# Weights and blank rows loaded in pieces beside a scan, and a layer-norm chain with centring in matrix products

## The chip, the cores and the metric

The kernel runs on one core of a Trainium2 chip, in float32. The metric is the device time of one execution in microseconds (us). Engine names as in the profile: PE is TensorE (PEld its weight loads), DVE VectorE, ACT ScalarE, POOL GpSimd, SP the engine that here only issues DMAs.

## What is computed

The input x is (4, 128, 16, 16): four batches of 256 tokens with 128 channels. Two parts follow one another.

```
xn = layer_norm(x) * g + b                       # per token, over the 128 channels
chunks = four groups of 32 channels              # each goes through the same Mamba block
  x, z = in_proj(chunk); xc = silu(conv4(x)); dt = softplus(...); B, C = x_proj(xc)
  h = exp(dt*A) * h + (dt*xc) * B                # scan over 256 tokens, 64 channels x 16 states
  y = (sum_s h*C + xc*D) * silu(z); out = out_proj(y)
y = layer_norm(layer_norm_in + skip), then proj, + bias, + x        (residual 1)
t = layer_norm(residual 1)
logits = t @ router.T; top 2 of 16 experts, softmax weights
out = residual 1 + sum over the 2 experts of w * down(silu(gate(t)) * up(t))
```

## The kernel before

**Layout.** Channels lie on the 128 partitions, tokens on the free axis. Two halves (hb) of 512 tokens hold two batches each; a group gr (4 of them) is one batch with its 4 chunks, as 128 partitions x 512 columns. One matrix product in float32 shows as two passes of PE.

**Prologue** (0 to 45 us). First layer norm, in_proj, convolution, x_proj and dt for all groups.

**Scan** (45 to 190 us): 64 steps k = 16*gr + s. In step k: SP spreads row s of B over the partitions (`spread_b`, two DMAs of 128 KB into a ring of four buffers, each waiting until POOL has used the buffer); POOL multiplies it with dt*x (`scan_input`, L336); ACT makes exp(dt*A) (`decay`, L501); DVE scans 512 columns (L687) and multiplies h with C (`weigh`, L695), which PE has spread into PSUM (`spread_c`); PE adds hc to the sum of the group (`sum_state`). In eleven steps (`POOL_WEIGHS`) POOL does the weighing. Each engine takes its instructions in the order in which the functions stand in its block.

**Chain of a batch.** When a group's 16 steps are done, its chain follows: gate (`finish_group`), out_proj and skip (i = 1), mean and centring (2), square and variance (3), Ln and Exp for 1/std (4), scaling, projection (5), residual, mean and centring again (6), square and variance (7), 1/std (8), router product, transposes to token rows and top 2 (9), one-hot and weights (10), and after the second batch of a half the rank of each token in its expert's list (11, `place_rows`). The tables `CHAIN_PE`, `CHAIN_ACT` and `CHAIN_DVE` say in which step (counted from step 18 of each batch, that is k = 18 + 16 b + key) an engine does which i. Batches 0 to 2 run beside the scan of the next group, the last one beside the experts, with the same tables counted in tiles.

**Experts** (190 to 293 us): 46 tiles (23 a half) of up to 128 token rows, sorted by expert. POOL sends the token rows to HBM by indirect DMA (`send`, L354), SP loads them back sorted (`load_rows`), and each tile goes through transpose (L974), gate and up, tanh, products, transpose (L992), down (L1000), and an indirect DMA back (`give_back`, L361). The rows of HBM have to be blank beforehand: two DMAs from rows[1] (L229). The expert weights, 6 MB, are three DMAs (L221, L223). All five stand in SP's queue between the load of x and `b_rows`, the write of B to HBM from which `spread_b` reads.

## Time and profile before

| what | value |
|---|---|
| median of 3 timed runs | 311.18 us (311.09 to 312.38) |
| the profiled execution itself | 309.32 us, its span 307.6 us |
| mean granted clock of PE | 0.911 of full |
| busy | PE 84%, DVE 63%, POOL 57%, ACT 55% of the span |
| DMA | 36.27 MB, most of it by SP's queue |

The span runs from the first to the last instruction; 1.7 us of the profiled execution lie outside it. All rows below are of this one execution.

### The profile page before, as it was taken

To read this page: it belongs to the slowest core of one execution; us is meant where nothing else is said; L and a number is where in the kernel's file an instruction comes from. 1 tells how busy PE (TensorE), PEld (TensorE's weight loads), DVE (VectorE), ACT (ScalarE), POOL (GpSimd) and SP (SyncE) were. 2 spreads that over 40 slices of the span, in tenths; PEclk is the share of its full clock that TensorE was granted. 3 is DMA by queue.
4 is the path that set the end of the run, shared out by engine and by line. 5 is a ranking of instruction groups with operands and counts; after the bars stand their busy time and mean duration, and the time that the engine had idled before them with its cause. 6 is when DMAs were issued, how large, how long until landed. Compare 5 with 4: busy or idle time off the path is not lost.

```text
span 307.6 us, 3789 instructions
## 1 busy us (share of the span) xinstructions
PE 258.3 (84%) x908; PEld 127.8 (42%) x908; DVE 194.7 (63%) x354; ACT 168.8 (55%) x355; POOL 176.4 (57%) x183
## 2 busy tenths in 40 slices
PE   8669605996899989999959997888798989999985
PEld 5532102221233333333523333255485656567653
DVE  0674718877879999688885998344347434445411
ACT  2679838653347635367332553278846656665630
POOL 8500039778898868598288980023235777553550
PEclk9999655999599985999958999899989999999999
DMA  7999936323343453244315345000000281311113
GB/s 247 348 305 234 204 121 202 132 67 111 128 139 126 129 159 111 79 144 140 94 59 150 127 139 140 0 20 18 26 28 30 70 241 51 113 34 64 42 45 102
DMA packets 32917, 36.27 MB, mean 118 GB/s; under 512 B 3489, under 2 KB 22433, under 8 KB 32897
## 3 DMA queue, kind: packets, MB, share of 16 engines
q1 hardware_dynamic: 30768, 31.56, 36.0%
q0 software_dynamic: 1984, 4.08, 4.0%
q10 hardware_dynamic: 144, 0.38, 0.4%
q8 instruction: 9, 0.15, 0.2%
q14 instruction: 12, 0.09, 0.1%
HBM read 28.09 MB, written 7.93 MB: 117 GB/s over the span
## 4 chain that ended last, share of the span: by engine, by line
PE 45%; DVE 10%; POOL 5%; issue 4%; ACT 4%; DMA 3%; DVEq 0%; POOLq 0%; ACTq 0%
PE bank L827 32%; DVE h L687 5%; PE bank L1000 5%; PE bank L992 2%; POOL rows_in L354 2%; DVE hc L695 2%; POOL u L336 2%; PE bank L974 1%; PE bank L1011 1%; PE bank L894 1%; PE bank L954 1%; DMA rows<-rows_in 1%; DMA got<-rows_out 1%; PE bank L950 1%; ACT L529 1%
## 5 line engine op out<-in xcount | busy, mean ns | idle before, releaser
L336 POOL TENSOR_TENSOR u<-dtx,Bs 128x512 f32<-128x512 f32 x64 | 80.8, 1280 | 20.0 <-DVE h L687 13.6
L687 DVE TENSOR_TENSOR_SCAN h<-bank,u 128x512 f32<-128x512 f32 x64 | 77.3, 1214 | 13.9 <-POOL u L336 7.7
L501 ACT ACTIVATE bank<-dt,cst,A 128x510 f32<-128x510 f32 x64 | 49.8, 778 | 61.9 <-DVE h L687 61.3
L827 PE MATMUL bank<-hc,ident 128*128 128x512 f32 x128 | 80.7, 718 | 1.4 <-DVE hc L695 0.9
L361 POOL DMA_INDIRECT rows_out<-rows x46 | 44.0, 956 | 56.1 <-ACT rows L579 52.4
L827 PE MATMUL bank<-BC,sel 64*128 64x512 f32 x64 | 35.0, 547 | 27.4 <-DVE hc L695 27.3
L827 PE MATMUL bank<-Wgu,xt 128*128 x92 | 51.0, 637 | 3.2 <-ACT xt L561 1.3
L796 DVE SCALAR_TENSOR_TENSOR th<-th,bank 128x256 f32<-128x256 f32 x46 | 19.3, 420 | 42.2 <-ACT th L567 42.2
L827 PEld LDWEIGHTS bank<-BC,sel 64*128 64x128 f32 x64 | 12.8, 200 | 73.8 <-DVE hc L695 59.5
L567 ACT ACTIVATE th<-bank,cst 128x256 f32<-128x256 f32 x46 | 21.8, 474 | 33.2 <-PE bank L827 33.1
L695 DVE TENSOR_TENSOR hc<-h,bank 128x512 f32<-128x512 f32 x53 | 34.9, 661 | 1.9 <-PE bank L827 1.9
L827 PEld LDWEIGHTS bank<-hc,ident 128*128 128x128 f32 x128 | 22.1, 211 | 22.0 <-issue 17.1
L1000 PE MATMUL bank<-Wd,hidt 128*128 x184 | 28.9, 280 | 1.0 <-ACT rows L579 1.0
L1000 PEld LDWEIGHTS bank<-Wd,hidt 128*128 128x128 f32 x184 | 24.6, 194 | 1.7 <-issue 1.6
L354 POOL DMA_INDIRECT rows_in<-tok,place x16 | 15.9, 993 | 13.1 <-DVE place L728 9.9
L330 POOL TENSOR_TENSOR dtx<-dt,xc 128x512 f32<-128x512 f32 x4 | 5.1, 1265 | 31.5 <-DVE dt L662 25.6
L992 PEld LDWEIGHTS bank<-ident,hid 128*128 128x128 f32 x92 | 13.0, 143 | 24.3 <-issue 22.6
L803 DVE TENSOR_TENSOR hid<-th,bank 128x256 f32<-128x256 f32 x46 | 19.3, 421 | 1.6
L579 ACT ACTIVATE rows<-bank,rows 128x128 f32<-128x128 f32 x46 | 16.9, 368 | 2.5 <-PE bank L1000 2.4
L992 PE MATMUL bank<-ident,hid 128*128 128x128 f32 x92 | 17.9, 276 | 0.3 <-ACT hidt L574 0.3
L827 PEld LDWEIGHTS bank<-Wgu,xt 128*128 128x128 f32 x92 | 14.0, 192 | 9.4 <-issue 8.3
L574 ACT ACTIVATE hidt<-bank 128x256 f32<-128x256 f32 x46 | 17.3, 377 | 0.3 <-PE bank L992 0.3
(136 smaller groups left out, 303.0 us busy)
## 6 DMA issues: line engine op xcount, KB each, us to landing
Bs<-b_rows SPq DMA_DIRECT2D x128, 128.0 KB, 3.0
rows_in<-rows SPq DMA_DIRECT2D x2, 1495.0 KB, 19.5
Wgu<-gate_w SPq DMA_DIRECT2D x1, 2048.0 KB, 10.4
Wgu<-up_w SPq DMA_DIRECT2D x1, 2048.0 KB, 15.9
rows<-rows_in SPq DMA_DIRECT2D x4, 390.0 KB, 5.5
...
rows_out<-rows POOLq DMA_INDIRECT x46, 2.2
```

Source lines behind the costliest of these rows:

```text
L336: g.tensor_tensor(u[:, k % 3], dtx[:, k // NS, :], Bs[:, k % RING_B], ALU.mult).then_inc(S["u_r"], 1)
L354: g.indirect_dma_start(out=rows_in[hb], out_offset=bass.IndirectOffsetOnAxis(ap=place[:, hb, c:c + 1], axis=0), in_=tok[:, hb, j, b, :], i ...
L361: g.indirect_dma_start(out=rows_out[hb], out_offset=bass.IndirectOffsetOnAxis(ap=slot, axis=0), in_=rows[hb][:, i, 0:C], in_offset=None).t ...
L501: a.activation(inner[0], inner[1], ACT.Exp, scale=A[:, s:s + 1], bias=zero).then_inc(S["dA_r"], 1)
L567: a.activation(th[:, n % 2, :], bank[GATE_UP[n % 2]][:, 0:F], ACT.Tanh, scale=0.5, bias=zero)\
L687: v.tensor_tensor_scan(h[:, k % 3], bank[DECAY[k % 2]][:], u[:, k % 3], 0.0, ALU.mult, ALU.add)\
L695: v.tensor_tensor(hc[:, k % 3], h[:, k % 3], bank[c_bank(k)][:], ALU.mult).then_inc(S["hc_r"], 1)
L796: v.scalar_tensor_tensor(th[:, n % 2, :], th[:, n % 2, :], 1.0, bank[GATE_UP[n % 2]][:, 0:F], ALU.add, ALU.mult)\
L803: v.tensor_tensor(hid[:, n % 3, :], th[:, n % 2, :], bank[GATE_UP[n % 2]][:, F:2 * F], ALU.mult)\
L827: return t.matmul(o, w, r, start=start, stop=stop).then_inc(S[name], 1)
L992: o = t.transpose(bank[TURN_HIDDEN][:, f * P:(f + 1) * P], hid[:, n % 3, f * P:(f + 1) * P], ident[:])
L1000: o = t.matmul(bank[DOWN][:, 0:P], hidt[:, n % 2, f * P:(f + 1) * P], Wd[:, bass.ds(e * (FH * C) + f * C, C)], start=f == 0, stop=f == FH - 1)
```

## The change

Two things at once. **Loads in pieces:** the three weight DMAs and the two blank-row DMAs leave the head of SP's queue. Eight pieces of blank rows (260 to 455 KB) follow `spread_b` of steps 4 to 11, and 48 pieces of weights (128 KB each) that of steps 12 to 59. **The chain:** out_proj, skip and centring become one sum of three products with centred matrices; the second centring is a product with `cen` = I - 1/128; the second 1/std is taken per token (two columns) and is applied when logits and token rows leave PSUM; counts and ranks come out of one accumulation of five products instead of sixteen; `own_tiles` becomes a step of its own; the last batch has tables of its own; half 1 is sent before tile 6 instead of 10. The diff without declarations, renamed arguments and semaphore names:

```diff
-SEND_TILE = 10
+SEND_TILE = 6
...
-CHAIN_PE = {1: 1, 2: 2, 4: 3, 6: 5, 7: 6, 9: 7, 11: 9, 13: 11}
-CHAIN_ACT = {3: 3, 5: 4, 8: 7, 10: 8, 12: 9}
-CHAIN_DVE = {0: 0, 1: 1, 2: 2, 5: 4, 6: 5, 7: 6, 10: 8, 11: 9, 12: 10, 13: 11}
+CHAIN_PE = {1: 1, 3: 3, 5: 5, 6: 6, 7: 7, 12: 11}
+CHAIN_ACT = {3: 3, 4: 4, 7: 6, 9: 8, 11: 9}
+CHAIN_DVE = {0: 0, 4: 4, 5: 5, 9: 9, 11: 10, 13: 11, 14: 12}
+LAST_PE = {1: 1, 2: 3, 4: 5, 5: 6, 6: 7, 8: 11}
+LAST_ACT = {1: 3, 2: 4, 5: 6, 6: 8, 7: 9}
+LAST_DVE = {0: 0, 2: 4, 4: 5, 6: 9, 7: 10, 8: 11, 9: 12}
...
-            for w, (src, name) in enumerate(((gate_w, "wg_in"), (up_w, "wu_in"))):
-                sp.dma_start(Wgu[:].rearrange("p (e w f) -> p w e f", w=2, f=F)[:, w],
-                             src.rearrange("e h f -> h e f")).then_inc(S[name], 16)
-            sp.dma_start(Wd[:].rearrange("p (e f h) -> p e f h", f=FH, h=C),
-                         down_w.rearrange("e (f p) h -> p e f h", p=P)).then_inc(S["wd_in"], 16)
-
-
-            sp.wait_ge(S["blank_r"], 1)
-            for hb in range(HALVES):
-                sp.dma_start(rows_in[hb].rearrange("(i p) c -> p i c", p=P), rows[1][:]).then_inc(S["blank_d"], 16)
+            def blank_rows(hb, i):
+                if hb + i == 0:
+                    sp.wait_ge(S["blank_r"], 1)
+                a, b = LOADS[i]
+                sp.dma_start(rows_in[hb][a * P:b * P].rearrange("(i p) c -> p i c", p=P), rows[1][:, a:b]).then_inc(S["blank_d"], 16)
+            def load_weights(e, w):
+                if w < 2:
+                    at = (2 * e + w) * F
+                    sp.dma_start(Wgu[:, at:at + F], (gate_w, up_w)[w][e]).then_inc(S[("wg_in", "wu_in")[w]], 16)
+                else:
+                    sp.dma_start(Wd[:, e * FH * C:(e + 1) * FH * C].rearrange("p (f h) -> p f h", h=C),
+                                 down_w[e].rearrange("(f p) h -> p f h", p=P)).then_inc(S["wd_in"], 16)
...
+                if k - 4 in range(HALVES * len(LOADS)):
+                    blank_rows(*divmod(k - 4, len(LOADS)))
+                if k - 12 in range(3 * E):
+                    load_weights(*divmod(k - 12, 3))
...
+            g.tensor_scalar(cen[:], ident[:], -1.0 / C, None, ALU.add).then_inc(S["ce_r"], 1)
+            pool.wait_ge(S["ce_r"], 1)
+            g.tensor_scalar(skip_c[:], cen[:], p("skip"), None, ALU.mult).then_inc(S["sc_r"], 1)
...
+            pool.wait_ge(S["om_r"], 2)
+            for q in range(PAIRS):
+                g.tensor_scalar(out_c[:, q, DI * q:DI * q + DI], p("out"), out_m[:], None, ALU.add).then_inc(S["oc_r"], 1)
+                g.tensor_scalar(out_c[:, q, DI * (1 - q):DI * (1 - q) + DI], ones[:, 0:DI], out_m[:], None, ALU.mult)\
+                    .then_inc(S["oc_r"], 1)
...
+                    act.wait_ge(S["c1_r"], b + 1)
+                    a.activation(sq[:, hb, cs], CHAIN[0], ACT.Square, bias=zero).then_inc(S["sq_r"], 1)
...
-                    inverse_std(hb, cs, HALVES + 2 * b, CHAIN[0], eps)
-                if i == 7:
-                    square(hb, cs, HALVES + 2 * b + 1)
+                    inverse_std(sq[:, hb, cs], HALVES + 2 * b, CHAIN[1], eps, sq[:, hb, cs])
+                if i == 6:
+                    act.wait_ge(S["c2_r"], b + 1)
+                    a.activation(xm[:, hb, cs], CHAIN[0], ACT.Copy).then_inc(S["x2_r"], 1)
+                    act.wait_ge(S["x2_r"], b + 1)
+                    a.activation(sq[:, hb, cs], xm[:, hb, cs], ACT.Square, bias=zero).then_inc(S["sq_r"], 1)
                 if i == 8:
-                    inverse_std(hb, cs, HALVES + 2 * b + 1, CHAIN[1], eps)
+                    rb = rs[:, PB * b:PB * (b + 1)]
+                    inverse_std(rb, HALVES + 2 * b + 1, CHAIN[1][:, PB * E:PB * E + PB], eps, rb)
...
-                    for j in range(TOP):
-                        a.activation(tok[:, hb, j, bl[0]:bl[-1] + 1, 0:C], CHAIN[1].rearrange("p (b c) -> p b c", c=C), ACT.Copy)\
-                            .then_inc(S["tok_r"], 1)
+                    for i, at in enumerate(bl):
+                        for j in range(TOP):
+                            a.activation(tok[:, hb, j, at, 0:C], CHAIN[0][:, i * P:(i + 1) * P], ACT.Copy,
+                                         scale=rs[:, PB * b + i:PB * b + i + 1]).then_inc(S["tok_r"], 1)
...
+            v.tensor_reduce(out_m[:], p("out"), AX.X, ALU.add).then_inc(S["om_r"], 1)
+            dve.wait_ge(S["om_r"], 1)
+            v.tensor_scalar(out_m[:], out_m[:], -1.0 / C, None, ALU.mult).then_inc(S["om_r"], 1)
...
-                    dve.wait_ge(S["op_r"], PAIRS * (b + 1))
-                    v.scalar_tensor_tensor(chk[:, hb, cs], chk[:, hb, cs], p("skip"), CHAIN[0], ALU.mult, ALU.add)\
-                        .then_inc(S["y2_r"], 1)
-                if i == 2:
-                    centre(hb, cs, HALVES + 2 * b, CHAIN[1], chk[:, hb, cs])
                 if i == 4:
-                    scale(hb, cs, HALVES + 2 * b, CHAIN[0])
+                    scale(hb, cs, HALVES + 2 * b, CHAIN[0], sq[:, hb, cs])
...
-                if i == 6:
-                    centre(hb, cs, HALVES + 2 * b + 1, CHAIN[0], X[:, hb, cs])
-                if i == 8:
-                    scale(hb, cs, HALVES + 2 * b + 1, CHAIN[1], "tn_r")
...
-                    dve.wait_ge(S["lg_r"], b + 1)
                     dve.wait_ge(S["tok_p"], b + 1)
-                    v.tensor_copy(L[hb][:, bs].rearrange("p b e -> p (b e)"), CHAIN[0][:, 0:PB * E]).then_inc(S["L_r"], 1)
+                    dve.wait_ge(S["rstd_r"], HALVES + 2 * b + 2)
+                    v.tensor_tensor(L[hb][:, bs], CHAIN[1][:, 0:PB * E].rearrange("p (b e) -> p b e", e=E),
+                                    rs[:, PB * b:PB * (b + 1)].rearrange("p (b o) -> p b o", o=1).broadcast_to([P, PB, E]),
+                                    ALU.mult).then_inc(S["L_r"], 1)
...
+                    if b % PAIRS == PAIRS - 1:
+                        dve.wait_ge(S["eq_r"], TOP * (b + 1))
+                        v.tensor_tensor(chosen[hb].rearrange("p (b e) -> p b e", e=E), oh[hb][:, 0], oh[hb][:, 1], ALU.add)\
+                            .then_inc(S["ch_r"], 1)
...
+                if i == 12 and b % PAIRS == PAIRS - 1:
+                    own_tiles(hb)
...
-                        pe.wait_ge(S["tok_r"], TOP * b)
+                        pe.wait_ge(S["tok_r"], TOP * PB * b)
+                    pe.wait_ge(S["sc_r"], 1)
+                    pe.wait_ge(S["oc_r"], 2 * PAIRS)
+                    t.matmul(CHAIN[0], skip_c[:], chk[:, hb, cs], start=True, stop=False)
                     for q in range(PAIRS):
-                        mm(CHAIN[0][64 * q:64 * q + 64], p("out"), y[:, b, q * T:(q + 1) * T], "op_r")
-                if i == 2:
-                    pe.wait_ge(S["y2_r"], b + 1)
-                    mean(CHAIN[1], chk[:, hb, cs])
+                        o = t.matmul(CHAIN[0], out_c[:, q], y[:, b, q * T:(q + 1) * T], start=False, stop=q == PAIRS - 1)
+                    o.then_inc(S["c1_r"], 1)
...
-                    variance(hb, cs, HALVES + 2 * b, CHAIN[0], mean_w[:])
+                    variance(hb, cs, HALVES + 2 * b, CHAIN[1], mean_w[:])
...
-                    mean(CHAIN[0], X[:, hb, cs])
+                    mm(CHAIN[0], cen[:], X[:, hb, cs], "c2_r")
                 if i == 7:
-                    variance(hb, cs, HALVES + 2 * b + 1, CHAIN[1], mean_w[:])
-                if i == 9:
-                    pe.wait_ge(S["tn_r"], b + 1)
+                    pe.wait_ge(S["x2_r"], b + 1)
                     for j, at in enumerate(blocks(b)):
-                        o = t.matmul(CHAIN[0][:, j * E:(j + 1) * E], tn[:, hb, at * P:(at + 1) * P], p("router"),
+                        t.matmul(CHAIN[1][:, j * E:(j + 1) * E], xm[:, hb, at * P:(at + 1) * P], p("router"), start=True, stop=True)
+                    for j, at in enumerate(blocks(b)):
+                        o = t.transpose(CHAIN[0][:, j * P:(j + 1) * P], xm[:, hb, at * P:(at + 1) * P], ident[:])
+                    o.then_inc(S["tok_p"], 1)
+                    pe.wait_ge(S["sq_r"], HALVES + 2 * b + 2)
+                    for j, at in enumerate(blocks(b)):
+                        o = t.matmul(CHAIN[1][:, PB * E + j:PB * E + j + 1], sq[:, hb, at * P:(at + 1) * P], mean_w[:, 0:1],
                                      start=True, stop=True)
-                    o.then_inc(S["lg_r"], 1)
-                    for j, at in enumerate(blocks(b)):
-                        o = t.transpose(CHAIN[1][:, j * P:(j + 1) * P], tn[:, hb, at * P:(at + 1) * P], ident[:])
-                    o.then_inc(S["tok_p"], 1)
+                    o.then_inc(S["var_r"], 1)
...
-                    pe.wait_ge(S["eq_r"], TOP * PAIRS * (hb + 1))
-                    pe.wait_ge(S["tok_r"], TOP * (b + 1))
-                    rank = bank[5][:, 64:64 + BLK * E]
-                    for j in range(TOP):
-                        t.matmul(rank, earlier[:], chosen[hb][:, j], start=j == 0, stop=False)
-                        for d in range(1, BLK):
-                            t.matmul(rank, ones[:], choice[:, hb, j, (BLK - 1 - d) * E:(2 * BLK - 1 - d) * E], start=False,
-                                     stop=j == TOP - 1 and d == BLK - 1)
-                    for j in range(TOP):
-                        for b in range(BLK):
-                            o = t.matmul(bank[5][:, 128:128 + E], ones[:], oh[hb][:, j, b], start=j == 0 and b == 0,
-                                         stop=j == TOP - 1 and b == BLK - 1)
+                    pe.wait_ge(S["ch_r"], hb + 1)
+                    pe.wait_ge(S["tok_r"], TOP * PB * (b + 1))
+                    at = 64
+                    for d in range(1, BLK + 1):
+                        o = t.matmul(bank[5][:, at:at + (BLK + 1) * E], ones[:],
+                                     choice[:, hb, (BLK - d) * E:(2 * BLK + 1 - d) * E], start=d == 1, stop=False)
+                    o = t.matmul(bank[5][:, at:at + BLK * E], earlier[:], chosen[hb], start=False, stop=True)
...
-                pe.wait_ge(S[name], 16)
+                pe.wait_ge(S[name], 16 * E)
...
```

## Rows read from the trace of the kernel before

**Rows 1.** Stretches: length, busy us of PE, PEld, DVE, ACT, POOL; PE clock; DMA share; GB/s.

```profile
85.87:119.41 33.54, 30.32 (x68) 11.52 (x69) 31.11 (x48) 18.79 (x31) 27.59 (x23) 0.89 0.43 131
119.41:158.00 38.59, 33.78 (x103) 15.12 (x102) 32.81 (x60) 18.71 (x30) 26.29 (x22) 0.90 0.36 109
158.00:188.97 30.97, 28.00 (x65) 10.51 (x65) 26.70 (x46) 15.12 (x23) 24.07 (x21) 0.91 0.50 150
196.00:249.50 53.50, 47.70 (x238) 30.41 (x239) 24.93 (x75) 33.56 (x97) 22.14 (x24) 0.97 0.16 45
251.00:278.00 27.00, 26.73 (x136) 16.87 (x135) 12.62 (x30) 17.98 (x60) 17.12 (x19) 1.00 0.24 74
```

**Rows 2.** Timeline, the scan's start: start us, us, engine line, what, [idle before <-releaser].

```profile
37.81 1.26 POOL L330 TENSOR_TENSOR dtx<-dt,xc 128x512 f32<-128x512 f32 x1 [25.55 <-DVE dt L662]
39.85 1.48 ACT L501 ACTIVATE bank<-dt,cst,A 128x510 f32<-128x510 f32 x2
43.97 1.26 POOL L336 TENSOR_TENSOR u<-dtx,Bs 128x512 f32<-128x512 f32 x1 [4.90 <-DMA Bs<-b_rows]
45.33 1.22 DVE L687 TENSOR_TENSOR_SCAN h<-bank,u 128x512 f32<-128x512 f32 x1 [7.46 <-POOL u L336]
```

**Rows 3.** Timeline of DVE: the scans of steps 4 and 12.

```profile
51.97 1.21 DVE L687 TENSOR_TENSOR_SCAN h<-bank,u 128x512 f32<-128x512 f32 x1
70.83 1.22 DVE L687 TENSOR_TENSOR_SCAN h<-bank,u 128x512 f32<-128x512 f32 x1 [0.66 <-ACT bank L501]
```

**Rows 4.** SP's queue in the timeline: an issue that takes long waits for room.

```profile
12.30 14.75 SPq L229 DMA_DIRECT2D rows_in<-rows  x2
27.10 7.13 SPq L235 DMA_DIRECT2D b_rows<-rows  x1
```

**Rows 5.** DMA issues of the page: KB each, median us from issue to landing.

```profile
Bs<-b_rows SPq DMA_DIRECT2D x128, 128.0 KB, 3.0
rows_in<-rows SPq DMA_DIRECT2D x2, 1495.0 KB, 19.5
```

**Rows 6.** Busy time by stretch, columns as in rows 1.

```profile
30.00:32.00 2.00, 1.65 (x4) 0.30 (x2) 0.66 (x1) 1.99 (x4) 0.00 (x0) 1.00 1.25 192
44.00:46.00 2.00, 0.00 (x0) 0.00 (x0) 0.67 (x1) 0.00 (x0) 1.77 (x2) 0.50 0.58 196
```

**Rows 7.** Groups in 44 to 192 us: busy us, mean ns of one, idle before.

```profile
L742 DVE SCALAR_TENSOR_TENSOR chk<-chk,par,bank 128x256 f32<-128x256 f32 x3 | 1.4, 481 | 6.6 <-PE bank L827 6.6
L605 DVE TENSOR_TENSOR xm<-xm,bank 128x256 f32<-128x256 f32 x6 | 2.5, 416 | 0.8 <-ACT bank L412 0.8
L827 PE MATMUL bank<-X,mean_w 128*128 128x256 f32 x6 | 1.8, 379 | 0.0
L543 ACT ACTIVATE tok<-bank 128x256 f32<-128x256 f32 x6 | 2.0, 382 | 1.5 <-DVE chk L760 1.5
```

**Rows 8.** Timeline beside the rank products of half 0.

```profile
148.31 0.41 PE L948 MATMUL bank<-choice,earlier 128*128 128x64 f32 x2 [0.18 <-issue]
149.38 1.21 DVE L687 TENSOR_TENSOR_SCAN h<-bank,u 128x512 f32<-128x512 f32 x1
150.12 1.91 PE L954 MATMUL bank<-choice,ones 128*128 128x16 f32 x16
155.07 1.22 DVE L687 TENSOR_TENSOR_SCAN h<-bank,u 128x512 f32<-128x512 f32 x1
```

**Rows 9.** Timeline: two small DVE operations beside a POOL operation.

```profile
112.25 2.19 DVE L771 TENSOR_TENSOR choice<-iota_e,topi 128x32 f32<-128x32 f32 x2
113.12 1.27 POOL L344 TENSOR_TENSOR hc<-h,Cs 128x512 f32<-128x512 f32 x1
```

**Rows 10.** Timeline beside the experts: tanh of tiles 4 and 5.

```profile
204.47 0.47 ACT L567 ACTIVATE th<-bank,cst 128x256 f32<-128x256 f32 x1 [0.99 <-PE bank L827]
209.27 0.47 ACT L567 ACTIVATE th<-bank,cst 128x256 f32<-128x256 f32 x1
```

**Rows 11.** The chain that ended last, in order of time: transpose of half 1's first tile.

```profile
247.42 0.34 PE bank L974
```

More of the change, by code:

```diff
@@ L167, in build @@
         L = [chk[:, hb, 0:BLK * E].rearrange("p (b e) -> p b e", e=E) for hb in range(HALVES)]
-        chosen = [choice[:, hb, :, (BLK - 1) * E:] for hb in range(HALVES)]
-        oh = [chosen[hb].rearrange("p j (b e) -> p j b e", e=E) for hb in range(HALVES)]
+        oh = [chk[:, hb, BLK * E:3 * BLK * E].rearrange("p (j b e) -> p j b e", j=TOP, e=E) for hb in range(HALVES)]
+        chosen = [choice[:, hb, BLK * E:] for hb in range(HALVES)]
         over = route[:, 0:E * BLK].rearrange("p (e k) -> p e k", k=BLK)
@@ L406, in square, with inverse_std @@
                 a.activation(sq[:, hb, cs], xm[:, hb, cs], ACT.Square, bias=zero).then_inc(S["sq_r"], 1)
-            def inverse_std(hb, cs, n, var, bias):
+            def inverse_std(tmp, n, var, bias, rstd):
                 act.wait_ge(S["var_r"], n + 1)
-                a.activation(sq[:, hb, cs], var, ACT.Ln, bias=bias).then_inc(S["ln_r"], 1)
+                a.activation(tmp, var, ACT.Ln, bias=bias).then_inc(S["ln_r"], 1)
                 act.wait_ge(S["ln_r"], n + 1)
-                a.activation(var, sq[:, hb, cs], ACT.Exp, scale=-0.5, bias=zero).then_inc(S["rstd_r"], 1)
+                a.activation(rstd, tmp, ACT.Exp, scale=-0.5, bias=zero).then_inc(S["rstd_r"], 1)
             for hb in range(HALVES):
@@ L585, in _ @@
                     copy_turned(n + 1)
-                if n in CHAIN_ACT:
-                    chain(BATCH - 1, CHAIN_ACT[n])
+                if n in LAST_ACT:
+                    chain(BATCH - 1, LAST_ACT[n])
                 if n < MOE_SLOTS:
@@ L728, in place_rows, with own_tiles @@
                 v.tensor_copy(place[:, hb, :], place_f).then_inc(S["place_r"], 1)
+            def own_tiles(hb):
+                v.tensor_tensor(within[:], ends.rearrange("p (o e) -> p o e", o=1).broadcast_to([P, TILES, E]), iota_t[:],
+                                ALU.is_le).then_inc(S["in_r"], 1)
                 dve.wait_ge(S["in_r"], hb + 1)
@@ L812, in _ @@
             for n in range(MOE_SLOTS):
-                if n in CHAIN_DVE:
-                    chain(BATCH - 1, CHAIN_DVE[n])
+                if n in LAST_DVE:
+                    chain(BATCH - 1, LAST_DVE[n])
                 gate(n)
@@ L1023, in _ @@
                     turn(n + 1)
-                if n in CHAIN_PE:
-                    chain(BATCH - 1, CHAIN_PE[n])
+                if n in LAST_PE:
+                    chain(BATCH - 1, LAST_PE[n])
                 if n < MOE_SLOTS:
```

32 lines of the change are left out of this document (16 added, 16 removed).

## The prediction

> **What bounds the kernel now.** I read the stretches first, then the timeline where two scan steps lie far apart, then what ended the waits. The time falls into three parts. (1) A gap ahead of the scan: POOL has dt*x ready at 39.07 us (37.81 + 1.26) and then stands idle 4.9 us for the spread B, and the first scan starts at 45.33 [rows 2]. SP's queue shows why: the blank rows took 14.75 us to issue and `b_rows` behind them another 7.13 [rows 4]. (2) The scan: PE is busy 90, 88 and 90% and DVE 93, 85 and 86% of the three stretches with a chain beside them, POOL 82, 68 and 78%, ACT only 56, 48 and 49% [rows 1]. No single engine is the limit; DVE and PE take turns. The large holes are at the chain: 5.69 us from scan to scan where PE did the rank products, against some 2 elsewhere [rows 8]. (3) The experts are bound by PE: 26.73 of 27.00 us busy; a tile is nine passes, so 136 passes are 15.1 tiles of 1.79 us [rows 1]. From 196 to 249.5 us there are 23 tiles, 41.2 us at that pace, in 53.5 us: 12.3 us go to the last batch's chain and to the wait for half 1.
>
> **The sum**, against the profiled 309.32 us.
>
> *Start of the scan, -4.6.* With weights and blanks gone from the head of the queue, `b_rows` goes out when its data is ready and B is there long before 39 us. A spread takes 3.0 us to land [rows 5], `b_rows` is a smaller DMA, so both fit between about 25 us and 39. u(0) then runs from 39.1 to 40.4. Next late is ACT: its two decays begin at 39.85 [rows 2], the first ends at 40.6. So the first scan starts at 40.7 instead of 45.33. The extra operations in this part (two small ones on DVE, six on POOL) cost nothing: POOL stands idle 25.55 us ahead of dtx [rows 2]. If that cover were gone, six operations no larger than half a dtx would be under 4 us.
>
> *Blank rows beside steps 4 to 11, +1.7.* The pieces together are 2 x 1495 KB = 3.06 MB [rows 5]; while only blanks ran, the queue moved 192 GB/s [rows 6], so 15.9 us. The spreads of a step are 0.262 MB; with them alone the engines were busy 0.58 at 196 GB/s [rows 6], so 0.78 us a step at full share, 6.2 for eight. That is 22.1 us of transfers, where steps 4 to 12 took 18.9 us (51.97 to 70.83) [rows 3]: 3.2 short. The ring gives a lead: a spread may start three steps ahead of its use, 3 x 1.7 us, less 3.0 to land and 0.6 for the second issue, 1.5 us. What is left is 1.7. Bounds: 0 if the slower steps behind swallow it, 4 if the lead is used up at every piece.
>
> *Weight pieces, 0.* 128 KB is half of a step's spreads, under 0.5 us of transfer, and the share in the three stretches is 0.36 to 0.50 [rows 1]; it rises to about 0.7. SP issues three DMAs a step in place of two. Bounds 0 and +1.
>
> *DVE in three chains beside the scan, -3.5.* Gone per batch: skip addition (L742) 0.48 [rows 7], two centrings and one scaling at 0.42 (L605's price), 1.7 us, 5.2 for three batches. The skip addition also stopped DVE for PE's out_proj: 6.6 us in three times [rows 7]. That is not all a gain, as PE was behind then too. As DVE is busy 85 to 93%, I take two thirds of 5.2; the bounds are 0 and 5.2 plus half of the 6.6, 8.5.
>
> *PE in these chains, +0.7.* A 256-column product costs 1.8 / 3 = 0.6 us [rows 7]. Three full ones replace two of half width, +0.6 to +1.2; one mean product goes, -0.6; the second variance (0.6) becomes two one-column products, four passes at 1.91 / 16 = 0.12 [rows 8], 0.5. I take +0.5 per batch, 1.5 for three, half of it on the path. Bounds 0 and 1.8.
>
> *Ranks of half 0, -2.5.* Before, PE was on them from 148.31 to 152.03, 3.7 us for 32 passes, and both the next C and DVE's `place_rows` wait for that [rows 8]. Ten passes at 0.12 are 1.2. `own_tiles` moves 1.2 us of DVE work one step later; it stays on DVE, so nothing is booked.
>
> *ACT, +0.5.* More per batch: one copy of 256 columns and four half-size token copies in place of two full ones (0.38 each [rows 7]; a half one at most that, so +0.8 at most), less for Ln and Exp on two columns. About +0.9 on an engine half idle, which hides it; where the next decay is late it shows. Bounds 0 and 3. Two waits move into the same step as what they wait for (PE's variance product behind ACT's square in steps 3 and 7 of the chain). Behind them on PE stands the spread of C for the step after next, so a wait under a step's slack costs nothing. Bounds 0 and 0.5 each, 3 in all.
>
> *Experts, -2.6.* Two pairs of table loads stay: tanh of tile 5 comes 4.80 us after that of tile 4, 3.0 over the pace [rows 10], twice. Ranks -2.5 as above. Half 1's first transpose came at 247.42, at the end of the chain through sends and loads [rows 11]; tables that end four tiles earlier, and the sends before tile 6, remove that wait, about 1 us. DVE -0.4, PE +0.5, token copies on ACT next to a table load +0.8. The eight sends now stand ahead of `give_back` 6 on POOL; the rows given back are not read until tile 38, so that is covered. Bounds -0.5 and -4.5.
>
> Sum: -4.6 + 1.7 - 3.5 + 0.7 - 2.5 + 0.5 - 2.6 = -10.3, so 299.0 us for an execution like the profiled one. That one was 1.9 us under the median of the runs shown, so the median comes to **300.9 us**.
>
> **Rivals.**
>
> *A. The blanks hold up the scan for their whole length.* The spread of a step stands behind a piece in the same queue, and a scan step can't begin without it. For it: `b_rows` behind the blanks took 7.13 us to issue alone [rows 4]. If no piece is covered, 15.9 us stand in place of my 1.7, and the median is 315. It decides from the point where the spreads land 10.3 us late over the eight steps. Against it: the ring's lead and steps of 2.4 us near step 12. Chance 0.06. The Trainium skill (DMA: Bandwidth & Descriptors, Queues, rings and completion order) says that on each DMA engine the descriptors of a ring are consumed in ring order, which speaks against putting large pieces ahead of small urgent ones; the trace agrees in the slow issue of `b_rows`.
>
> *B. PE's clock.* The granted clock is 0.89, 0.90 and 0.91 in the three stretches [rows 1]; PE is granted either 2.4 or 1.2 GHz, so 22, 20 and 18% of them, 20.7 us, ran at 1.2 GHz. PE had been partly idle ahead of such times: at 44 to 46 us it stood still at 0.50 [rows 6]. A chain with fewer stops of DVE could keep PE busier, or the waits of the first steps on B could stretch them. Half as much again at the low level, 10 us in which PE does half its work, is up to +5: 306. Half as much less gives 296. Chance of a loss of this size 0.12, inside the range.
>
> *C. POOL holds up small DVE operations.* Two one-hot comparisons of 32 columns took 2.19 us in one batch, ending with a POOL product that began at 113.12 and took 1.27 [rows 9]. The change adds one such operation per half and moves others about. If each of five meets a POOL product, 1.3 us each, 6.5 in all: 307. Chance 0.08. The Trainium skill (SBUF — State Buffer, SBUF: two separate sides) says that DVE with two SBUF inputs and GpSimd exclude each other for a whole instruction; the trace agrees here, with both ends at 114.4 us.
>
> *D. More than booked.* DVE no longer stops for out_proj, and all of 8.5 us shows: 295.5, and with the best ends of the other terms 292. Chance 0.10.
>
> *E. Nearly nothing.* Only the start is gained, and blanks (4), ACT and the same-step waits (3) use it up: 310 to 312. Chance 0.05.
>
> **From this to the numbers.** Forecast with its bounds 0.59, B 0.12, C 0.08, D 0.10, E 0.05, A 0.06. The range 293.5 to 307.5 holds the forecast, B, C and half of D. About 0.5% is what a measurement of this kernel can tell from no change (309.6 to 312.7): faster 0.87, same 0.05, slower 0.08 (A, and a bad end of E).
>
> **What would show it.** Right: first scan near 40.7 us; POOL's waits for Bs in steps 5 to 12 of 0 to 4 us in sum; the step with the ranks near 3 us; DVE's three waits ahead of L742 gone with nothing like them; tile 22 to 23 without a wait. Wrong: waits for Bs beyond 10 us, a clock under 0.85 between 45 and 185 us, PE waiting for ACT in the chain, or a scan part no shorter than before apart from its start.

## The result and the profile after

The changed kernel takes 300.32 us (median of four executions, 299.74 to 303.0) where the kernel before takes 311.13 on the same chip: ratio 0.9705 [0.9648, 0.9762]. A second series on another chip gave 303.53 us against 313.18, 0.9671 [0.9625, 0.9718]. The forecast was 300.9. The total came out; its parts did not. The profiled execution is 300.14 us against 309.32, its span 298.1 against 307.6. The stretches between the marks that both kernels share:

| stretch | before, us | after, us | change | forecast |
|---|---|---|---|---|
| span's start to first scan | 45.33 | 40.72 | -4.6 | -4.6 |
| scan of step 0 to step 12 | 25.5 | 27.8 | +2.3 | +1.7 |
| step 12 to the last scan | 118.1 | 118.8 | +0.7 | -4.8 |
| last scan to the end | 118.6 | 110.8 | -7.8 | -2.6 |
| sum | | | -9.4 | -10.3 |

Read this way the scan kept none of the 4.8 us that its four terms (DVE -3.5, PE +0.7, ranks -2.5, ACT +0.5) gave it, and the experts gained three times what they were booked. The two misses have opposite signs and nearly the same size.

One of the prediction's own signs of being wrong is there: the scan part, from the first scan to the last, is not shorter than before but longer (146.6 us against 143.6; 149.0 in the second series).

The page of the kernel after: instructions and busy times.

```profile
span 298.1 us, 3777 instructions
PE 254.5 (85%) x872; PEld 127.0 (43%) x872; DVE 194.2 (65%) x342; ACT 168.6 (57%) x367; POOL 180.1 (60%) x189
```

The start of the scan, in the timeline of the kernel after (start us, us, engine line, what, [idle before <-releaser]), against [rows 2].

```profile
38.01 1.26 POOL L355 TENSOR_TENSOR dtx<-dt,xc 128x512 f32<-128x512 f32 x1 [22.63 <-DVE dt L696]
39.21 1.48 ACT L526 ACTIVATE bank<-dt,cst,A 128x510 f32<-128x510 f32 x2
39.35 6.17 POOL L361 TENSOR_TENSOR u<-dtx,Bs 128x512 f32<-128x512 f32 x5
40.72 2.44 DVE L721 TENSOR_TENSOR_SCAN h<-bank,u 128x512 f32<-128x512 f32 x2 [2.65 <-ACT bank L526]
...
47.78 1.27 POOL L361 TENSOR_TENSOR u<-dtx,Bs 128x512 f32<-128x512 f32 x1 [2.27 <-DMA Bs<-b_rows]
```

POOL goes from dtx to u without the 4.90 us for B, the next late is ACT's first decay, and the scan starts at 40.72, as worked out. From 47.78 on POOL waits for B again, now behind the blank pieces. How late the old order was varies: with all five loads at the head, the first scan came at 45.33 us in the profile before, and at 47.6 and 47.7 in two later kernels that keep them there (chain alone, ranks alone). The loads in pieces start it at 40.4 to 42.0 in every profile. So the early start is worth 4.6 us against this one execution, and up to 7 against the others.

Busy time by stretch, kernel after: length, busy us of PE, PEld, DVE, ACT, POOL; PE clock; DMA share; GB/s. The first two are steps 0 to 12 and 12 to 63; the other five are the stretches of [rows 1].

```profile
40.72:68.54 27.82, 21.12 (x35) 6.85 (x36) 21.12 (x24) 16.76 (x24) 21.11 (x17) 0.77 1.01 228
68.54:187.34 118.80, 103.45 (x234) 41.62 (x234) 102.34 (x154) 56.97 (x99) 90.80 (x74) 0.87 0.61 177
...
83.59:115.02 31.43, 26.89 (x68) 10.80 (x66) 28.06 (x44) 17.71 (x32) 26.28 (x22) 0.95 0.63 192
115.02:159.10 44.08, 39.82 (x91) 16.56 (x90) 36.86 (x57) 18.91 (x34) 30.85 (x25) 0.85 0.58 172
159.10:187.34 28.24, 24.21 (x59) 10.45 (x58) 25.59 (x43) 15.09 (x26) 21.19 (x18) 0.88 0.62 169
193.88:240.19 46.31, 42.60 (x216) 27.14 (x215) 23.82 (x72) 34.12 (x99) 23.11 (x24) 1.00 0.22 67
241.00:268.00 27.00, 26.67 (x136) 16.77 (x135) 12.48 (x31) 17.86 (x60) 16.58 (x18) 1.00 0.20 63
```

The DMA share is 1.01 in steps 0 to 12. Groups 1 and 3 became shorter (33.5 to 31.4, 31.0 to 28.2), group 2 longer (38.6 to 44.1). From the tanh of tile 0 to that of tile 22, 52.3 became 46.3; the pace of the experts behind is unchanged (26.73 and 26.67 us busy in 27.00).

### The profile page after: what moved, and what is told of

Its sections match the earlier page's. It is cut to its first block and busy times, and to the rows that moved or that the text cites. A ratio compares the mean times of both kernels' runs of the same rounds, so it can differ in the third digit from the quotient of the medians.

```text
span 298.1 us, 3777 instructions
## 1 busy us (share of the span) xinstructions
PE 254.5 (85%) x872; PEld 127.0 (43%) x872; DVE 194.2 (65%) x342; ACT 168.6 (57%) x367; POOL 180.1 (60%) x189
## 3 DMA queue, kind: packets, MB, share of 16 engines
q1 hardware_dynamic: 34656, 31.56, 38.6%
## 5 line engine op out<-in xcount | busy, mean ns | idle before, releaser
L361 POOL TENSOR_TENSOR u<-dtx,Bs 128x512 f32<-128x512 f32 x64 | 80.8, 1275 | 21.9 <-DMA Bs<-b_rows 11.2
L721 DVE TENSOR_TENSOR_SCAN h<-bank,u 128x512 f32<-128x512 f32 x64 | 77.3, 1215 | 13.9 <-ACT bank L526 9.5
L386 POOL DMA_INDIRECT rows_out<-rows x46 | 44.1, 960 | 51.1 <-ACT rows L610 46.5
L861 PE MATMUL bank<-Wgu,xt 128*128 x92 | 50.4, 630 | 1.1 <-ACT xt L592 0.7
L861 PEld LDWEIGHTS bank<-hc,ident 128*128 128x128 f32 x128 | 21.8, 210 | 24.8 <-issue 16.9
L355 POOL TENSOR_TENSOR dtx<-dt,xc 128x512 f32<-128x512 f32 x4 | 5.1, 1264 | 25.7 <-DVE dt L696 22.6
L837 DVE TENSOR_TENSOR hid<-th,bank 128x256 f32<-128x256 f32 x46 | 19.3, 420 | 1.6
L861 PEld LDWEIGHTS bank<-Wgu,xt 128*128 128x128 f32 x92 | 13.9, 188 | 6.9 <-issue 5.6
```

What stands on the lines that cost most here:

```text
L361: g.tensor_tensor(u[:, k % 3], dtx[:, k // NS, :], Bs[:, k % RING_B], ALU.mult).then_inc(S["u_r"], 1)
L386: g.indirect_dma_start(out=rows_out[hb], out_offset=bass.IndirectOffsetOnAxis(ap=slot, axis=0), in_=rows[hb][:, i, 0:C], in_offset=None).t ...
L721: v.tensor_tensor_scan(h[:, k % 3], bank[DECAY[k % 2]][:], u[:, k % 3], 0.0, ALU.mult, ALU.add)\
L837: v.tensor_tensor(hid[:, n % 3, :], th[:, n % 2, :], bank[GATE_UP[n % 2]][:, F:2 * F], ALU.mult)\
L861: return t.matmul(o, w, r, start=start, stop=stop).then_inc(S[name], 1)
```

## The experiments

All ratios are to the kernel before on the same chip and in the same series (medians 311.13 for the result, then 313.3, 313.18 and 313.51 us). Stretches are read in one profiled execution each, and two executions of the same kernel differ there: steps 0 to 12 of the changed kernel took 27.8 and 30.2 us, its last part 110.8 and 113.0. In the table each cell is the length and, behind the stroke, how much of it PE was granted 1.2 GHz (from the granted clock of the stretch; the rest is 2.4 GHz).

| kernel | ratio | steps 0-12 | 12-34 | 34-50 | 50-63 | last scan to end |
|---|---|---|---|---|---|---|
| before | 1 | 25.5 / 8.9 | 48.6 / 14.0 | 38.5 / 7.8 | 31.1 / 5.6 | 118.6 |
| after | 0.9705 | 27.8 / 12.8 | 46.5 / 10.3 | 44.1 / 13.6 | 28.3 / 6.8 | 110.8 |
| after, again | 0.9671 | 30.2 / 21.6 | 48.3 / 12.5 | 43.0 / 14.8 | 27.4 / 3.4 | 113.0 |
| loads alone | 0.9892 | 29.5 / 19.3 | 46.7 / 9.1 | 42.3 / 11.6 | 31.3 / 6.1 | 118.9 |
| chain alone | 0.9621 | 25.0 / 8.3 | 44.6 / 6.8 | 39.8 / 5.5 | 27.0 / 3.2 | 113.3 |
| blanks first | 0.9485 | 25.6 / 9.4 | 46.5 / 11.5 | 41.7 / 12.4 | 28.7 / 6.8 | 111.0 |
| owners late | 0.9640 | 29.8 / 19.6 | 46.4 / 8.9 | 36.8 / 2.7 | 30.4 / 9.9 | 114.4 |
| blanks first, owners late | 0.9520 | 25.7 / 10.2 | 46.0 / 10.3 | 36.8 / 6.1 | 30.4 / 6.5 | 113.0 |
| warm gap | 0.9692 | 30.0 / 12.9 | 47.6 / 10.1 | 44.6 / 13.9 | 27.0 / 3.2 | 113.2 |
| weights in pairs | 0.9666 | 30.2 / 20.0 | 47.0 / 12.8 | 44.6 / 13.9 | 27.1 / 3.2 | 112.8 |
| old pace at the end | 0.9853 | 30.2 / 19.7 | 47.0 / 13.1 | 44.2 / 16.9 | 27.0 / 3.1 | 119.1 |
| ranks alone | 0.9887 | 26.2 / 11.2 | 48.6 / 9.0 | 38.9 / 8.1 | 30.0 / 3.4 | 114.7 |
| loads in free time | 0.941 | 25.7 / 10.1 | 45.0 / 12.8 | 39.6 / 8.8 | 30.4 / 5.7 | 111.5 |

**The two halves.** The loads in pieces on the kernel before, and the new chain with the five old DMAs at the head of the queue.

```diff
-            for w, (src, name) in enumerate(((gate_w, "wg_in"), (up_w, "wu_in"))):
...
-            sp.wait_ge(S["blank_r"], 1)
-            for hb in range(HALVES):
...
+                if k - 4 in range(HALVES * len(LOADS)):
+                    blank_rows(*divmod(k - 4, len(LOADS)))
+                if k - 12 in range(3 * E):
+                    load_weights(*divmod(k - 12, 3))
```

> The kernel before with only the loads in pieces beside the scan; the chain is the old one. Theory (terms add up): the first scan starts near 40.7 us instead of 45.3, waits of u for Bs in steps 5 to 12 give back 2.6 us of it, the rest stays: 2 us faster than before, 0.993 of it. Rival (the pieces disturb the chain or PE's clock as well): no change or slower than before, although the scan starts early.

> The kernel after with the weights and blank rows at the head of SP's queue again; the chain is the new one. Theory (terms add up): the first scan starts at 45.3 us again, the scan is as long as before (143 to 145 us from first to last start), the expert part from the last scan's start on is some 6 us or more shorter than the 118.6 us of before: 6 to 8 us faster than before, 0.975 to 0.98. Rival (the gain of the experts came from an earlier clock phase): the expert part is over 115 us long again.

Loads alone: 310.66 us, 0.9892 [0.9823, 0.996]. Chain alone: 300.85 us, 0.9621 [0.9565, 0.9676]. The chain is worth 3.8%, and steps 12 to 63 fall with it from 118.1 to 111.4 us, more than the 4.8 booked. The loads are worth 1.1% alone and, on top of the chain, nothing: 0.9671 and 0.9705 stand no lower than 0.9621. In the profiles, the 4.8 us of the scan were gained in the kernel with the chain alone and not in the one with the loads as well (118.8 us behind step 12); where they went is read below. The start of chain alone is late, at 47.69, because POOL waited 7.16 us for B where it waited 4.90 before [rows 2]:

```profile
46.32 4.93 POOL L353 TENSOR_TENSOR u<-dtx,Bs 128x512 f32<-128x512 f32 x4 [7.16 <-DMA Bs<-b_rows]
```

Every kernel of the table with blank pieces beside steps 4 to 11 takes 27.8 to 30.2 us for steps 0 to 12 (29.5 to 30.2 in six of seven), every other one 25.0 to 26.2.

**Where the blank rows stand.** Both blank DMAs whole, right behind the load of x; everything else as changed.

```diff
+            sp.wait_ge(S["blank_r"], 1)
+            for hb in range(HALVES):
+                sp.dma_start(rows_in[hb].rearrange("(i p) c -> p i c", p=P), rows[1][:]).then_inc(S["blank_d"], 16)
 ...
-                if k - 4 in range(HALVES * len(LOADS)):
-                    blank_rows(*divmod(k - 4, len(LOADS)))
```

> The kernel after, but both blank-row transfers (16 us of transfer) stand right behind the load of x; only the weights stay in pieces beside the scan. Theory (pieces of blanks ahead of Bs in one queue cost the scan 2.6 us in steps 4 to 12): b_rows waits a few us behind the blanks, yet the first scan stays at 40.7 us, u no longer waits for Bs in steps 5 to 12, and 2 to 3 us are gained on the kernel after: about 298. Rival (PE at 1.2 GHz behind its idle time makes the 4.07 us hole between steps 4 and 5): that hole stays and under 1 us is gained.

297.2 us, 0.9485 [0.9409, 0.9561], the fastest of the kernels with one edit. Steps 0 to 12, and 12 to 63, of this kernel:

```profile
40.40:66.00 25.60, 19.66 (x35) 6.55 (x36) 21.05 (x25) 16.80 (x24) 21.12 (x18) 0.82 0.43 138
66.00:182.90 116.90, 104.47 (x234) 41.66 (x233) 102.23 (x154) 56.88 (x99) 90.46 (x74) 0.87 0.63 178
```

The share of DMA falls from 1.01 to 0.43, the scan still begins at 40.40, and steps 0 to 12 take what they took before the change. The rival that stood against this run has its hole too: between the scans of steps 4 and 5 lie 4.09 us here as in the kernel after (4.07), so that hole is not the wait for B. What went is the time of the steps behind it. What POOL waited for in these steps (us in total, times, longest), first after, then this kernel:

```profile
POOL u L361 <- DMA Bs<-b_rows: 6.2, 7, 2.3
```

```profile
POOL u L356 <- DMA Bs<-b_rows: 0.3, 1, 0.3
```

**Or PE's clock.** Steps 0 to 12 with blank pieces also ran 12.8 to 21.6 us at 1.2 GHz, without them 8.3 to 11.2. To part the two causes, products without use keep PE busy in the gap ahead of the scan.

```diff
+            pe.wait_ge(S["bcl_r"], GROUPS)
+            keep_warm(26)
```

> The kernel after with 26 products without use (6 us of them) on PE between the first spread of C and the scan, where PE stands idle 7.5 us. Theory (PE is granted 1.2 GHz after that idle time, from 36.5 to 50.1 us, and this makes the 4.07 us hole between steps 4 and 5): the granted clock stays full there, the hole is below 2.5 us, and 1 to 2 us are gained unless the blank pieces take them. Rival (waits for Bs make the hole): the hole stays at 4 us.

304.0 us, 0.9692 [0.9651, 0.9734]: no gain beside the 303.53 of the same series. The hole between steps 4 and 5 did close, from 4.29 to 1.90 us, as the theory had it; the steps behind it became longer by as much. First the gap and the steps in the changed kernel (second series), then with the products.

```profile
35.00:41.00 6.00, 2.50 (x3) 0.58 (x3) 3.22 (x7) 5.48 (x9) 2.62 (x3) 0.53 0.00 0
41.00:71.20 30.20, 24.34 (x33) 7.49 (x34) 21.31 (x24) 17.55 (x25) 21.17 (x17) 0.64 1.01 214
```

```profile
35.00:41.00 6.00, 6.00 (x18) 4.06 (x19) 3.17 (x7) 5.22 (x8) 2.67 (x3) 0.50 0.01 3
41.10:71.10 30.00, 25.47 (x70) 11.05 (x70) 21.42 (x25) 17.48 (x25) 21.06 (x18) 0.78 1.03 213
```

The clock of steps 0 to 12 rose from 0.64 to 0.78, so 8.7 us fewer at 1.2 GHz, and the length went from 30.20 to 30.00. The transfers bound this stretch: with them there, a higher clock shortened nothing. Without the blank pieces the hole of some 4 us may be worth filling; blanks first together with the products was not tried.

**Issues of the weight pieces.** In a step SP issues three DMAs where it issued two: in one step two spreads (1.12 us), a piece (0.59) and the spreads again in the timeline after:

```profile
106.72 1.12 SPq L252 DMA_DIRECT2D Bs<-b_rows  x2
107.88 0.59 SPq L238 DMA_DIRECT2D Wgu<-gate_w  x1
108.51 1.08 SPq L252 DMA_DIRECT2D Bs<-b_rows  x2
108.81 1.27 POOL L361 TENSOR_TENSOR u<-dtx,Bs 128x512 f32<-128x512 f32 x1 [2.75 <-DMA Bs<-b_rows]
```

Fewer and larger pieces (24 of two experts in place of 48) would help if the issues held the spreads up.

```diff
-                if k - 12 in range(3 * E):
-                    load_weights(*divmod(k - 12, 3))
+                if k - 12 in range(0, 3 * E, 2):
+                    load_weights(*divmod((k - 12) // 2, 3))
```

> The kernel after with the same weights in 24 pieces of two experts, beside every second step, in place of 48 pieces beside every step. Theory (SP's issuing is the limit: three issues take 1.78 us a step, so SP cannot catch up after its 3 us wait for b_rows and the spreads land late): u's waits for Bs from step 12 on, some 5 us in the kernel after, fall below 2, the stretch from step 34 to step 50 is 2 us or more shorter, 1 to 3 us gained on the whole. Rival (the bytes are what delays the spreads): the waits for Bs stay as they are, as do the stretches.

> The kernel after once more, as the measure for the other kernels of this group on the same chip. Every theory: 0.965 to 0.975 of the kernel before, first scan at 40.5 to 41 us, some 44 us from the scan of step 34 to that of step 50.

303.45 us, 0.9666 [0.9619, 0.9713], beside 303.53, 0.9671 for the changed kernel in the same series. POOL's waits for B from 70 to 192 us were 4.1 us in sum, against 5.0 and 6.8 in the two profiles of the changed kernel, where under 2 was expected, and the time did not follow. Nothing shows the issues to be the bound.

**`own_tiles` and rival C.** In every kernel with `own_tiles(0)` at step 48 the largest hole of the scan is there. Timeline after:

```profile
151.33 1.22 DVE L721 TENSOR_TENSOR_SCAN h<-bank,u 128x512 f32<-128x512 f32 x1
...
153.05 1.56 DVE L763 TENSOR_TENSOR within<-route,iota_t 128x368 f32<-128x368 f32 x1
154.37 1.12 POOL L379 DMA_INDIRECT rows_in<-tok,place  x1 [0.17 <-issue]
154.64 0.54 DVE L766 TENSOR_REDUCE route<-within 128x23 f32<-128x368 f32 x1
155.21 2.84 DVE L768 TENSOR_SCALAR owner<-route 128x23 uint32<-128x23 f32 x1
155.51 1.28 POOL L361 TENSOR_TENSOR u<-dtx,Bs 128x512 f32<-128x512 f32 x1
156.73 1.27 POOL L369 TENSOR_TENSOR hc<-h,Cs 128x512 f32<-128x512 f32 x1
157.97 2.32 DVE L721 TENSOR_TENSOR_SCAN h<-bank,u 128x512 f32<-128x512 f32 x2
```

An operation on 23 columns takes 2.84 us; it ends at 158.05, POOL's two products behind one another at 158.00. Scan to scan it is 6.64 us. In the kernel before, the same three operations stood one step earlier and met no product of POOL: 0.54, 0.53 and 0.18 us. The experiment puts it behind the last `weigh`.

```diff
-                if i == 12 and b % PAIRS == PAIRS - 1:
+                if i == 12 and b == BATCH - 1:
...
+            own_tiles(0)        # behind weigh(STEPS - 1)
```

> The kernel after, but own_tiles of half 0 runs behind the last scan step instead of in step 48. Theory (POOL's products hold up DVE's small operations; the reduced table of owners took 2.84 us there and the comparison 1.56): the 6.6 us between the scans of steps 48 and 49 shrink to about 2.5, no operation of own_tiles takes over 0.6 us, and the whole is 3 to 4 us shorter than the kernel after: about 296.5 us. Rival (PE or POOL bound that stretch anyway): the hole moves to a neighbouring step and under 1 us is gained.

301.58 us, 0.964 [0.9583, 0.9697]. The same operations (groups: busy us, mean ns of one, idle before), after the last scan step:

```profile
L766 DVE TENSOR_REDUCE route<-within 128x23 f32<-128x368 f32 x1 | 0.5, 535 | 0.0
...
L763 DVE TENSOR_TENSOR within<-route,iota_t 128x368 f32<-128x368 f32 x1 | 0.5, 534 | 0.0
...
L768 DVE TENSOR_SCALAR owner<-route 128x23 uint32<-128x23 f32 x1 | 0.2, 176 | 0.0
```

Beside POOL's products they take 1.56 and 2.84 us, away from them 0.53 and 0.18; the reduction, 0.54 us in both places, met none. The hole between the scans of steps 48 and 49 went from 6.64 to 1.72 us, and steps 34 to 63 fell from 72.3 and 70.4 to 67.2 us: 1.5 us of the 4.9 came back at step 50 (3.75 against 2.29). On the total little of it is left, where 3 to 4 us were expected: 0.964 against 0.9671 and 0.9705 is within the intervals. In the trace another 1.5 us come back between the last scan and the first tanh (8.06 against 6.54 us), of which PE stood 3.1 us at 1.2 GHz in this run and none in the other.

**DVE's share of the chain.** Three operations of half size put back per batch for batches 0 to 2, that is 9 x 0.42 = 3.8 us of DVE work beside the scan.

```diff
+                    if b < BATCH - 1:
+                        dve.wait_ge(S["rstd_r"], HALVES + 2 * b + 1)
+                        for again in range(3):
+                            v.tensor_tensor(spare[:, b], sq[:, hb, cs], CHAIN[0], ALU.mult).then_inc(S["sp_r"], 1)
```

> The kernel after with three products of 256 columns on DVE (0.42 us each, results unused) added to each of the three chains beside the scan, ahead of the scaling: what the change took from DVE there, put back. Theory (DVE sets two thirds of the pace): the scan is 2 to 3 us longer, 0.974 to 0.977 of the kernel before where the kernel after has 0.967. Rival (PE and waits set the pace): under 1 us longer. Other rival (DVE alone sets it): 3.8 us longer.

306.7 us, 0.9795 [0.9716, 0.9875], 1.2% above the 0.9671 of the changed kernel, so about 3.9 us by the medians; the intervals just touch, so it can be far less. The group shows the price:

```profile
L781 DVE TENSOR_TENSOR spare<-sq,bank 128x256 f32<-128x256 f32 x9 | 3.8, 420 | 3.3 <-ACT sq L438 3.1
```

By the medians, DVE work in the chains is worth all of its length; the two thirds of the term lie within the intervals. (The profiled execution was 1.4% above the median, so its stretches carry no argument.)

**Ranks alone.** The new layout of `choice` and the sum of five products on the kernel before.

```diff
-                    for j in range(TOP):
-                        ... 16 + 16 products
+                    for d in range(1, BLK + 1):
+                        o = t.matmul(bank[5][:, at:at + (BLK + 1) * E], ones[:], ...
+                    o = t.matmul(bank[5][:, at:at + BLK * E], earlier[:], chosen[hb], start=False, stop=True)
```

> The kernel before with only the counts and ranks changed: one sum of five products in place of sixteen products, one addition more on DVE. Theory (PE's rank products were what the scan and the experts waited for): the 5.69 us between the scans of steps 47 and 48 become some 3.2, the 5.04 us between tanh of tiles 12 and 13 some 2.6, 4 to 5 us faster than before, about 0.985. Rival (DVE's small operations beside POOL's products hold the hole open): the hole in the scan stays over 5 us and under 3 us are gained in all.

308.97 us, 0.9887 [0.9808, 0.9966]. Timeline, in the place of [rows 8]:

```profile
150.52 1.21 DVE L687 TENSOR_TENSOR_SCAN h<-bank,u 128x512 f32<-128x512 f32 x1
...
151.88 1.26 POOL L336 TENSOR_TENSOR u<-dtx,Bs 128x512 f32<-128x512 f32 x1 [1.29 <-DVE h L687]
151.95 1.27 DVE L775 TENSOR_TENSOR choice<-chk 128x64 f32<-128x64 f32 x1
153.32 1.09 PE L952 MATMUL bank<-choice,ones 128*128 128x80 f32 x8 [1.48 <-issue]
153.64 1.22 DVE L687 TENSOR_TENSOR_SCAN h<-bank,u 128x512 f32<-128x512 f32 x1
...
158.35 1.22 DVE L687 TENSOR_TENSOR_SCAN h<-bank,u 128x512 f32<-128x512 f32 x1
```

PE's rank products are short as worked out (1.09 us for eight passes at 2.4 GHz). But the sum that they need, 64 columns on DVE, took 1.27 us beside POOL's u, and the two gaps of steps 46 to 48 went from 2.56 + 5.69 to 3.12 + 4.71: -0.4 us, not -2.5. In the changed kernel, whose tables also place the steps otherwise, steps 45 to 48 took 9.56 us against 12.09 before; some 1.2 us of these 2.5 are `own_tiles`, which left for the next step, and the other 1.3 are the ranks and the tables together. In the experts, where the same change stands free, tile 0 to 22 went from 52.3 to 50.0 us: -2.3, as booked.

**The last batch's pace.** The changed kernel with the tables of the last batch and the tile of the sends set back.

```diff
-SEND_TILE = 6
+SEND_TILE = 10
...
+LAST_PE, LAST_ACT, LAST_DVE = CHAIN_PE, CHAIN_ACT, CHAIN_DVE
```

> The kernel after, but the last batch's chain runs beside the experts by the same tables as beside the scan (up to tile 14 instead of 9) and half 1 is sent before tile 10 instead of 6. Theory (the earlier tables and sends removed PE's wait for half 1 and let tiles 10 to 22 run at 1.8 us): tanh of tile 22 comes 1 to 3 us later after that of tile 0 than the 46.3 us of the kernel after, the whole 1 to 3 us later. Rival (the cheaper chain itself, ranks above all, brought the 6 us): under 0.5 us of difference.

309.26 us, 0.9853 [0.9783, 0.9922], against 303.53 in the same series, where 1 to 3 us were expected: 5.7 us of the change hang on these lines. Tile 0 to 22 takes 52.8 us, as before the change (52.3), although the cheaper ranks are in it, against 46.3 and 48.2. Its PE waits for single members of the chain (190 to 245 us), and its tanh steps show the holes:

```profile
PEld bank L859 <- ACT sq L551: 1.3, 1, 1.3
PEld bank L859 <- DVE xm L634: 1.9, 1, 1.9
```

```profile
204.01 0.47 ACT L596 ACTIVATE th<-bank,cst 128x256 f32<-128x256 f32 x1 [2.06 <-PE bank L859]
208.85 0.47 ACT L596 ACTIVATE th<-bank,cst 128x256 f32<-128x256 f32 x1
```

Before, the table loads made a 4.80 us step at tiles 4 to 5 [rows 10]. In the changed kernel the first pair stands between tiles 1 and 2, a step of 4.28 us (the second makes one of 4.42):

```profile
196.15 0.47 ACT L598 ACTIVATE th<-bank,cst 128x256 f32<-128x256 f32 x1 [0.38 <-PE bank L861]
196.81 1.28 ACT L555 ACT_TABLE_LOAD   x1
...
199.13 1.28 ACT L567 ACT_TABLE_LOAD   x1
200.43 0.47 ACT L598 ACTIVATE th<-bank,cst 128x256 f32<-128x256 f32 x1
```

**Versions.** Both edits together, and the loads where the queue has room: gate weights and blanks behind x, up weights after the third spread, down weights in eight pieces of two experts from step 8 on, `own_tiles(0)` late.

```diff
+            load_weights(0, 0)
+            sp.wait_ge(S["blank_r"], 1)
+            for hb in range(HALVES):
+                sp.dma_start(rows_in[hb]..., rows[1][:]).then_inc(S["blank_d"], 16)
...
+                if k == RING_B - 1:
+                    load_weights(0, 1)
+                if k - 8 in range(0, 2 * (E // 2), 2):
+                    load_weights((k - 8) // 2, 2)
```

> The kernel after with both blank-row transfers right behind the load of x and own_tiles of half 0 behind the scan; the 48 pieces of weights stay beside steps 12 to 59. Theory (the two gains add): 6 us from the blanks and 2 from own_tiles, 0.940 to 0.945 of the kernel before. Rival (the hole of own_tiles hides waits for spreads that then show elsewhere): no faster than with the blanks alone, 0.9485.

> The kernel after with the loads in the stretches in which the DMA engines stand idle: gate weights and blank rows right behind x, up weights in one transfer behind the fourth spread of B, down weights in eight pieces beside steps 8 to 22, and own_tiles of half 0 behind the scan. Theory (each piece beside the scan delays the spreads, and own_tiles is held up by POOL): first scan near 40.7 us, waits of u for Bs under 3 us in all, no hole of 6.6 us; 0.935 to 0.945 of the kernel before. Rival (weights beside the scan cost nothing, so only blanks and owners count): as blanks_owners of the same group, within 1 us.

Blanks first and owners late: 297.33 us, 0.952 [0.9439, 0.96]; no better than blanks first alone (0.9485). Free time: 294.94 us (290.3 to 295.13), 0.941 by the medians, without an interval. It beats the kernel before and the changed one: 0.941 is 2.7 and 3.0% under the 0.9671 and 0.9705, and its longest execution is under the shortest of the changed kernel (299.74). Against blanks first and owners late, 297.33 in the same series, it is 2.4 us by the medians, with ranges that overlap. Steps 0 to 12 and 12 to 63:

```profile
41.00:66.70 25.70, 19.94 (x35) 6.67 (x36) 21.02 (x25) 17.45 (x25) 20.88 (x18) 0.80 0.67 193
66.70:181.60 114.90, 102.67 (x234) 40.21 (x233) 98.10 (x151) 56.96 (x99) 90.25 (x74) 0.88 0.47 140
```

Its steps 0 to 12 carry large loads at a share of 0.67 and still take 25.7 us, so a load beside the scan did not cost anything there; the steps at a share of 1 did.

## Why the prediction was right in its total and wrong in two parts

- **Start of the scan, -4.6: right**, with the next late (ACT's decay) as named.
- **Blank rows, +1.7: mechanism right, size too small.** Steps 0 to 12 lost 2.3 us in one execution and 4.7 in the other. The step that failed is the lead of the ring, 1.5 us taken off the 3.2 that the transfers were short. Even the full 3.2 is on the small side: in six of seven profiles with the pieces the loss is 4.0 to 4.7, and what makes the rest of it isn't shown. With blanks first both the waits for B and the loss are gone. Of rival A this is the small end: it named 10.3 us of lateness as its point, and POOL waited 6.2, above the 0 to 4 that were to be the sign of being right. That 22.1 us of transfers stood against 18.9 us of steps was the warning, and it was in the working.
- **Weight pieces, 0: nearly right, about 1 us too small.** Chain alone and blanks first differ in the weights only; steps 12 to 63 took 111.4 and 116.9 us, with 15.5 and 30.7 us at 1.2 GHz. At the end of group 2 the pieces do cost something: POOL waits for B at step 31, and step 32 takes 2.5 to 3.4 us in the kernels with the new chain and pieces there, 1.7 to 1.8 in the two without. The larger part lies elsewhere, in steps 34 to 38 and 51 to 55 (the latter 7.2 us for chain alone, 9.7 for the kernel after). The first of the two, for chain alone and for the kernel after:

```profile
117.30:124.86 7.56, 7.56 (x20) 3.14 (x18) 6.34 (x8) 3.79 (x7) 7.28 (x7) 1.00 0.54 154
```

```profile
115.02:126.73 11.71, 11.71 (x22) 4.53 (x21) 6.57 (x8) 4.05 (x7) 7.87 (x7) 0.71 0.76 226
```

PE is busy without a gap in both, and what differs is its clock: 0 and 6.8 us at 1.2 GHz. Free time has no piece behind step 22 and takes 12.12 us for the same steps, with PE busy for all 12.12 and 7.7 us of it at 1.2 GHz. So here the low clock makes the length, and the pieces are not needed for it. Why the clock fell here in one kernel and not in another stays open. No run gave the new chain the early start with no load beside the scan at all.

- **DVE in the chains, -3.5: borne out in size, within wide bounds.** Putting 3.8 us back cost about 3.9, and chain alone took 6.7 us off steps 12 to 63. DVE's 6.6 us ahead of the skip addition [rows 7] are gone, but another wait grew in their place: ahead of the scaling DVE now waits for ACT's 1/std, 3.6 us where it was 0.8 [rows 7]. From 68 to 188 us of the kernel after:

```profile
DVE h L721 <- ACT bank L526: 6.1, 6, 2.2
DVE xm L636 <- ACT sq L437: 3.6, 3, 1.6
```

- **PE in the chains, +0.7, ACT, +0.5, same-step waits, 0:** none was tried by itself. ACT's may be too small: DVE's waits for it (these two rows) rose from 4.7 us before to 9.7, and to 7.1 with the chain alone; how much of that shows in the length is not known.
- **Ranks in the scan, -2.5: wrong, -0.4 by themselves and at most -1.3 in the changed kernel.** The step read PE's products as what DVE waits for. They were, but the new sum on DVE takes their place, held by POOL; then DVE's own `place_rows` is late.
- **`own_tiles`, 0: wrong.** "It stays on DVE, so nothing is booked" overlooked that an operation's length depends on where it stands: 1.2 us of work became about 5. Among the kernels of the table the hole of 6.6 us behind the scan of step 48 is in each with this order and in none without it. Its removal shows 3.2 to 5.1 us in steps 34 to 63 and within the noise on the total. This is rival C, which stood as a case of its own, where its price belonged into the sum.
- **Experts, -2.6: wrong, -7.8 and -5.6 in the two executions.** The ranks (-2.3) were right, both pairs of table loads stay (4.28 and 4.42 us, 4.81 twice before), and the wait for half 1 is gone with the 1 us that it was booked at (tile 21 to 22 takes 1.88 us, not 2.96). The failed step is that the earlier tables and sends were worth this 1 us and no more: 5.7 us of the total hang on them, because the chain's members made holes in other tiles too. How much of that is the tables and how much the send tile was not tried apart. Another 1.7 us of the gain is PE's clock at the turn: last scan to first tanh took 8.24 us before, with 3.4 us at 1.2 GHz, and 6.54 in both profiles after, with none. Ranks alone, with the old chain, took 6.55 with none.
- **Rival B** (clock): it came in part, and in both directions. Before, PE stood at 1.2 GHz for 36.2 us of the scan and 6.8 us behind it; in the first profile after, for 43.5 us of the scan and not at all behind it. The sum is nearly the same (43.0 and 43.5), its place is not, and that is a part of both misses.

So the right number is owed to errors that cancel: some 5.5 us too good for the scan, 5.2 too bad for the experts.
